# Later slots for the rotated sum, its casts and its rests, in a causal attention layer between other layers

**Trace summary.** The page is one execution under the profiler, slowest core; times in us unless marked ns, Lnnn a source line. Parts: engine busy times, 40 slices in busy tenths (PEclk is TensorE's granted clock), DMA queues, the critical chain, the costliest instruction groups (busy, mean ns, idle before and its releaser), DMA issues.

```text
span 1353.4 us, 29381 instructions
## 1 busy us (share of the span) xinstructions
PE 1236.0 (91%) x10244; PEld 740.4 (55%) x10276; DVE 1101.1 (81%) x3037; ACT 822.6 (61%) x1524; POOL 661.0 (49%) x970
## 2 busy tenths in 40 slices
PE   6999899887889899999999999998999999999996
PEld 3666566665544444444444444443676676676674
DVE  6999998766888899999899999887777777777753
ACT  3444445565458888888788888885444444444443
POOL 4444454566545566666666766655332232232221
PEclk9999999998879999999899999999999999999999
DMA  6100000003225555555555555521000000000000
GB/s 194 33 1 1 1 1 1 3 9 110 67 66 151 154 152 155 164 161 153 153 159 160 161 159 160 152 68 42 9 17 9 9 17 8 9 17 8 9 17 16
DMA packets 79735, 99.23 MB, mean 73 GB/s; under 512 B 11685, under 2 KB 56165, under 8 KB 79589
## 3 DMA queue, kind: packets, MB, share of 16 engines
q1 hardware_dynamic: 79588, 97.36, 24.3%
HBM read 41.69 MB, written 46.66 MB: 65 GB/s over the span
## 4 chain that ended last, share of the span: by engine, by line
PE 67%; DVE 13%; issue 6%; DMA 4%; POOL 4%; ACT 4%; SPq 1%; POOLq 0%; DVEq 0%; ACTq 0%
PE ps L1330 8%; PE ps L1276 6%; PE ps L537 5%; PE ps L1885 4%; PE ps L1929 4%; PE ps L1919 4%; PE ps L1909 4%; PE ps L1818 4%; DVE att_stacks L266 3%; PE ps L1831 3%; PE ps L1290 3%; PE ps L514 2%; ACT att_e L1194 2%; PE ps L524 2%; PE ps L529 2%
## 5 line engine op out<-in xcount | busy, mean ns | idle before, releaser
L1194 ACT ACTIVATE att_e<-ps 128x512 f32<-128x512 f32 x640 | 349.5, 604 | 62.2 <-PE ps L1276 58.5
L1136 POOL TENSOR_SCALAR_AFFINE_SELECT att_e<-att_e 128x512 f32<-128x512 f32 (+1 forms) x320 | 174.1, 545 | 166.4 <-ACT att_e L1194 164.0
L1276 PE MATMUL ps<-att_stacks 50*128 50x384 bf16 (+3 forms) x1024 | 222.7, 310 | 33.6 <-ACT att_e L1194 20.5
L1290 PE MATMUL ps<-att_stacks 48*128 48x384 bf16 (+3 forms) x1024 | 217.7, 310 | 8.7 <-DVE att_top L1009 3.9
L1330 PE MATMUL ps<-att_e,att_v 128*32 128x256 f32 (+2 forms) x2560 | 212.6, 405 | 2.9 <-POOL att_e L1136 0.7
L1276 PEld LDWEIGHTS ps<-att_stacks 50*128 50x128 bf16 x1024 | 66.9, 95 | 215.5 <-issue 108.4
L1006 DVE TENSOR_REDUCE att_top<-ps 128x2 f32<-128x1024 f32 x128 | 155.4, 1218 | 30.0 <-PE ps L1310 27.4
L1008 DVE TENSOR_REDUCE att_top<-ps 128x2 f32<-128x768 f32 x128 | 121.6, 950 | 16.4 <-PE ps L1310 13.6
L1510 DVE TENSOR_REDUCE moe_top<-ps 128x1 f32<-128x512 f32 x128 | 84.4, 681 | 13.1 <-PE ps L1811 9.0
L1310 PEld LDWEIGHTS ps<-att_future_bf 64*128 64x128 bf16 x1280 | 75.6, 98 | 25.5 <-issue 2.8
L1310 PE MATMUL ps<-att_future_bf 64*128 64x128 bf16 (+1 forms) x1280 | 84.4, 209 | 0.0
(11 more groups left out here) (199 smaller groups left out, 2803.3 us busy)
## 6 DMA issues: line engine op xcount, KB each, us to landing
att_stacks<-att_laid_out SPq DMA_DIRECT2D x128, 192.0 KB
att_o_laid<-att_o_groupT SPq DMA_DIRECT2D x64, 256.0 KB, 3.1
att_laid_out<-att_prep SPq DMA_DIRECT2D x32, 384.0 KB, 3.0
att_prep<-att_prep SPq DMA_DIRECT2D x64, 128.0 KB, 2.4
att_laid_out<-att_prep SPq DMA_DIRECT2D x32, 256.0 KB, 3.1
x<-in_x SPq DMA_DIRECT2D x16, 256.0 KB, 3.1
att_laid_out<-att_prep SPq DMA_DIRECT2D x32, 128.0 KB, 2.8
att_o_heads<-att_o_laid SPq DMA_DIRECT2D x16, 256.0 KB, 3.5
```

The lines of the kernel that those rows point to most:

```text
L1136: nc.gpsimd.affine_select(blocks, blocks, pattern, ALU.is_ge, 0.0, 0, -1).then_inc(causal_ok, 1)
L1194: nc.scalar.activation(e[:, j, i * N:i * N + N], ps[:, BK_SCORE + i, :], ACT.Exp, scale=DH ** -0.5).then_inc(exp_ok, 1)
L1276: last = nc.tensor.matmul(ps[:, BK_SCORE + i, c:c + N - tile * P], k_stack[rows, u, pair, tile * P:tile * P + P], q_stack[rows, u, pair, t ...
L1290: nc.tensor.matmul(top_bank(n, i)[:, c:c + (qt + 1) * P], q_stack[rows, u, head // 2, qt * P:qt * P + P], k_stack[rows, u, head // 2, 0:(q ...
```

**Timings so far.**

| | before |
|---|---|
| time, median of 3 | 1349.53 us |
| time of the profiled execution | 1355.34 us |
| its span | 1353.4 us |
| TensorE matmul busy | 1236.0 us (91%) |
| VectorE busy | 1101.1 us (81%) |
| ScalarE busy | 822.6 us (61%) |
| GpSimd busy | 661.0 us (49%) |
| share of the chain that ended last | PE 67%, DVE 13%, issue 6%, DMA 4%, POOL 4%, ACT 4% |

**Reference program.**

```python
q = split_heads(x @ Wq.T)          # 16 heads of 8
k = split_heads(x @ Wk.T)
v = split_heads(x @ Wv.T)
q = _apply_rope(q)                 # t * cos + rot(t) * sin
k = _apply_rope(k)
scores = einsum('bhtd,bhsd->bhts', q, k) / sqrt(8)
scores = where(causal, -inf, scores)
out = einsum('bhts,bhsd->bhtd', softmax(scores), v)
return out.transpose(0, 2, 1, 3).reshape(B, T, 128) @ Wo.T
...
x = x + _layernorm(_L1_attn_ref(_layernorm(x), ...))
```

**Patch.** On GpSimd the sum of the rotated q moves from slot 4 to 5; the sum of the rotated k from 9 to 10, its first rest from 10 to 12, its second from 13 to 14. On ScalarE the first cast of k moves from slot 10 to 11. All the rest, the other casts and the amount of work among it, stays.

```diff
@@ gpsimd, step @@
                         if live(g):
-                            for w, slots_of in enumerate(((4, 6, 8), (9, 10, 13))):
+                            for w, slots_of in enumerate(((5, 6, 8), (10, 12, 14))):
                                 if n == slots_of[0]:
                                     add_rotated(g, w)
                                 for part in range(2):
                                     if n == slots_of[1 + part]:
                                         take_rest(g, w, part)
@@ scalar, step @@
-                        for w, part_slots in enumerate(((6, 8), (10, 13))):
+                        for w, part_slots in enumerate(((6, 8), (11, 13))):
                             if live(g) and n in part_slots:
                                 take_part(g, w, part_slots.index(n))
```

**Outcome.** Run time went up by 2.9%.

The changed kernel takes 1390.2 us, the median of four runs (1384.33 to 1396.52); the kernel before, run beside it, takes 1350.27 us (1348.42 to 1351.62). The ratio is 1.0289, with a 95% interval of 1.0255 to 1.0322: 2.9% slower, 40 us in all and 2.9 us in each of the 14 steps that have both jobs. The profiled execution took 1384.33 us against 1355.34 us before, 29 us apart.

A forecast was written before the change was run, and what follows sets the result against it. TensorE was taken to set the pace, busy 32.2 of 34.5 us a step; 0.9 us of stall less part of 0.6 given back, plus some clock kept, made 0.6 to 0.7 us per step, 9 us over 14 steps: 1340 us, 1329 to 1352.

The forecast's parts named there:

- The last k part's DMAs should still land before the next step: End of a step: the last k part is ready some 2 us later, yet its DMAs still land in time.
- the strongest way to the other side: Stacked loads land past the next step's start; each step loses 0.4 us net, 1355 us; chance of slower by over 0.2%: 0.16.
- the stall in the middle of the step: TensorE idle 1.25 us per step, awaiting ScalarE's exponentials of slot 11, held up in slot 10; granted clock 0.95 in one step.
- Most of the stall in the middle of the step goes, 0.9 us less 0.6 given back, and some clock kept: 9 us in all: Exponentials of slot 11 start about 0.9 us sooner; net gain 0.6 to 0.7 us per step over 14 steps.
- The wait of 0.37 us and the cast: ScalarE's wait for GpSimd's k sum and its cast (about 0.5 us net), both claimed to be taken out of slot 10.
- 0.6 us of new waiting on ScalarE in slot 13: ScalarE's cast in slot 13 waits 0.6 us for GpSimd's first rest; TensorE feels part in slots 14 and 15.
- for that sum: GpSimd's sum of the rotated k, for which ScalarE's waits were put at 10.4 us over 400 us.
- The q sum one slot later costs nothing: Its cast in slot 6 waits some 0.4 us, in what was idle time of ScalarE.

**Why the prediction was wrong.**

The forecast was 1340 us, faster by 9; the kernel became 40 us slower, 1390.2 us against 1350.27. The main cause is the last subtraction of k on GpSimd, moved from slot 13 to 14: the third bf16 part of k is ready 2.0 us later in the step, the DMAs that lay it out and load it as stacked operands land after the next step could begin, and TensorE waits for them at the start of every step, 23.5 us in 11 waits over 400 us against 1.4 us in 3. With that one subtraction put back in slot 13 the changed kernel took 1352.45 us. With all slots as changed, but the DMA reading a part that is ready earlier, it took 1349.65 us.

- **"The last k part's DMAs should still land before the next step": this step failed.** The delay was foreseen at some 2 us and measured 2.0. What wasn't worked out was the slack. From the end of the subtraction the chain needs 7.3 us: 0.3 us to issue the laying out, three other DMAs ahead in SyncE's order, the issue of the load, and 4.1 us from there to the landing. Before, 8.4 us lay between that end and the next step in the step read, so at most 1.1 us of the 2.0 could be taken up, and none of it was idle time. The signs were in the trace of before: in 8 of 11 steps the first weight load already waited for this DMA (5.5 us in 400 us), and three of TensorE's own waits ended with it, up to 0.9 us. The case was named as the strongest way to the other side, but at 0.4 us a step and 1355 us; it cost 2.9.
- **Why it cost more than the wait.** In the traces a step took 37.2 us in place of 34.5. TensorE's idle time in it grew from 2.0 to 4.0 us, which is the wait for the stacks (2.1 us in the mean, 23.5 / 11). Its busy time grew from 32.5 to 33.2 us for the same matmuls, which fits the clock: behind one such wait the granted clock was 0.50 for 3.2 us, level 1.2 GHz, which loses up to 1.6 us. The forecast counted only the clock that the stall in the middle of the step costs, not that of a new stall at its start; the mean granted clock over 400 us didn't rise but went from 0.97 to 0.96. Moving the subtraction alone, in the kernel before, cost 27 us; beside the other moves it cost 38. The subtraction then begins another 0.3 us later (23.1 against 22.8 us behind the start of GpSimd's product in slot 1, 21.0 before; means of 12 steps). Whether that makes the whole difference wasn't measured.
- **"Most of the stall in the middle of the step goes, 0.9 us less 0.6 given back, and some clock kept: 9 us in all": this step failed too, and would have by itself.** The sum, cast and first rest of k moved without the last subtraction gave 1351.48 us, ratio 1.0011 (0.9990 to 1.0031): nothing. The wait of 0.37 us and the cast weren't taken away but moved: ScalarE waits 0.38 us for the sum in slot 11 now. The stall of 1.25 us did go, but four smaller waits of 1.59 us in sum came for it: TensorE now waits for ScalarE in three slots and for VectorE's maxima in one. With all moves but the last subtraction, its waits for those two engines were 18.0 us in 400 us against 19.7 before, 1.7 us less in some 11 steps, and its waits for the stacks rose from 1.4 to 7.1 us even so. The clock was kept, 1.00 against 0.97. With the DMA freed from the last subtraction in both orders, the changed one had 5.4 us less of TensorE's busy time in 400 us and as much more idle time: 4.1 us more of waits for the stacks and 2.6 us more of waits for VectorE. The rest of the loads' chain, with the landing of the laying out, was close behind too.
- **"0.6 us of new waiting on ScalarE in slot 13": held.** ScalarE waits 7.8 us in 11 waits there, 0.7 us each. It was subtracted from the gain, but not followed on into the last subtraction: ScalarE's exponentials of slot 14 stand behind that wait, and GpSimd's subtraction stands behind those. A small misreading beside it: the 10.4 us of ScalarE's waits "for that sum" of k hold two waits, 2.1 us, for the sum of q.
- **"The q sum one slot later costs nothing": held.** Moved alone it gave 1350.0 us, ratio 0.9994 (0.9971 to 1.0017), with a wait of ScalarE of some 0.5 us in each step where 0.4 were expected.

**What to carry to other kernels.**

When work is moved to a later slot, follow each product to its last reader, through the queue that issues its DMAs and through their landing, and set that length against the time left; a row in which that DMA already ends short waits, of the weight loads too, says that the slack is nearly nil. A subtraction of 1.2 us on an engine busy half the time set the pace here, because 7.3 us of DMAs hang on it. And a stall of the busiest engine that is cleared in one slot isn't a gain until the slots behind it have been looked through: here ScalarE, VectorE's maxima and the loads of the stacks themselves were close enough behind to hand all of it back.

**What the runs showed of the hardware.**

- The laying out of the third part and the load of the stacks (two DMAs of 192 KB) took 7.3 us from the end of the subtraction to the first reader, and more than half of it wasn't the queue's issuing: the load took 4.10 us from the end of its first issue. The Trainium skill, "DMA: Bandwidth & Descriptors", section "Anatomy of one DMA — SWDGE (gpsimd) path", says of the DMA engines that they don't wait on semaphores, and that such a wait happens on the sequencer that issues, ahead of dispatch. The DMAs here are issued by SyncE, and their chain agrees: SyncE's rows L933, L880 and L909 all stand behind the row L900 that waited for the last subtraction.
- A wait of 2.65 us on TensorE was followed by 3.2 us at a granted clock of 0.50, while the four waits of at most 0.56 us spread over slots 12 to 15 left it at 1.00. Not every long wait lowers it: behind two of the waits for the stacks, 1.51 us at 678.18 and 1.43 us at 826.82, it was 1.00. Over 400 us one stall a step (11 waits for ScalarE, 12.8 us) went with 0.97 and many short ones (35 waits, 12.0 us) with 1.00, in the two kernels in which the laying out didn't wait for the last subtraction. So here the same idle time cost more in one piece than in several; other waits grew at the same time, and the two came out even.
